# Second message layer of a sorted graph kernel: node blocks read from SBUF by a register's offset instead of from a table in DRAM

**Trace summary.** How to read it: one execution, slowest core, us unless ns; L and a number is a source line. 1 busy time by engine, 2 the same in 40 slices (tenths; PEclk the granted TensorE clock), 3 DMA queues, 4 the chain that set the end, 5 groups by cost and what they waited for, 6 DMA issues and landing times.

```text
span 3461.3 us, 68734 instructions
## 1 busy us (share of the span) xinstructions
PE 2703.5 (78%) x11106; PEld 1569.9 (45%) x11106; DVE 2313.7 (67%) x4997; ACT 2047.9 (59%) x6541; POOL 2238.1 (65%) x1670
## 2 busy tenths in 40 slices
PE   1488888888888887968888778877887888788825
PEld 1244444444444444744444444444444444444415
DVE  6088888888888886336666666666666666666726
ACT  2544444444444442347777777777777777777713
POOL 0077777777777774017777777777777777777720
PEclk9999999999999998569999999999999999999955
DMA  4644444444444444039999999999999999999996
GB/s 110 199 101 111 113 110 111 113 110 111 113 110 110 113 110 50 14 71 177 177 183 187 180 181 179 180 179 182 181 177 178 178 180 181 178 179 180 178 194 155
DMA packets 470975, 504.05 MB, mean 146 GB/s; under 512 B 122196, under 2 KB 451297, under 8 KB 470809
## 3 DMA queue, kind: packets, MB, share of 16 engines
q0 software_dynamic: 159744, 272.74, 47.4%
q1 hardware_dynamic: 278444, 176.24, 21.4%
q10 hardware_dynamic: 32746, 54.66, 5.1%
HBM read 257.16 MB, written 271.82 MB: 153 GB/s over the span
## 4 chain that ended last, share of the span: by engine, by line
SPq 36%; issue 12%; DMA 5%; PE 4%; DVE 1%; POOL 1%; ACT 1%; ACTq 0%; DVEq 0%; POOLq 0%
SPq L508 8%; SPq L519 7%; SPq L522 7%; SPq L509 4%; SPq L520 4%; SPq L523 4%; DMA sums<-acc,where 2%; PE pq L625 2%; PE pw L625 2%; DMA x_sb<-sums 1%; DMA one<-ids 1%; POOL sums L614 1%; SPq L374 1%; DMA acc<-sums 0%; PE pq L657 0%
## 5 line engine op out<-in xcount | busy, mean ns | idle before, releaser
L614 POOL DMA_INDIRECT sums<-acc,where x832 | 1319.8, 1586 | 650.8 <-issue 399.5
L603 POOL DMA_INDIRECT one<-table,one x832 | 917.6, 1103 | 427.3 <-issue 191.7
L914 ACT ACTIVATE two<-st,sh_r 128x160 f32<-128x160 f32 x2496 | 866.9, 428 | 26.4
L625 PE MATMUL pq<-acc,one 128*128 128x481 f32 x1664 | 872.3, 608 | 4.7 <-ACT acc L926 4.0
L625 PE MATMUL pq<-two,one 128*125 128x449 f32 x1664 | 686.2, 555 | 5.3 <-DVE two L1205 5.3
L625 PE MATMUL pq<-one 125*128 125x160 f32 (+1 forms) x1666 | 326.9, 347 | 344.9 <-DMA one<-table 172.0
L625 PE MATMUL pw<-fc,hT 64*128 64x192 f32 (+1 forms) x3328 | 428.6, 377 | 156.8 <-DVE two L1205 156.0
L625 PEld LDWEIGHTS pq<-one 125*128 125x128 f32 (+1 forms) x1666 | 271.8, 217 | 502.5 <-DMA one<-table 475.6
L625 PEld LDWEIGHTS pw<-fc,hT 64*128 64x128 f32 x3328 | 287.9, 196 | 375.5 <-DVE two L1205 191.0
L625 PEld LDWEIGHTS pq<-two,one 128*125 128x125 f32 x1664 | 296.7, 188 | 291.6 <-issue 283.7
L1217 DVE COPY acc<-pq 128x481 f32<-128x481 f32 x208 | 136.8, 658 | 422.0 <-PE pq L625 294.0
(11 more groups left out here) (198 smaller groups left out, 3192.9 us busy)
## 6 DMA issues: line engine op xcount, KB each, us to landing
one<-ids SPq DMA_DIRECT2D x416, 128.0 KB
one<-table SPq DMA_DIRECT2D x416, 80.0 KB
one<-ordered SPq DMA_DIRECT2D x416, 64.0 KB
ordered<-in_edge_attr ACTq DMA_DIRECT2D x200, 125.0 KB
sums<-sT ACTq DMA_DIRECT2D x200, 117.2 KB
acc<-sums SPq DMA_DIRECT2D x14, 1050.0 KB
one<-table,one POOLq DMA_INDIRECT x832
sums<-acc,where POOLq DMA_INDIRECT x832
```

The costliest lines, as they stand in the source:

```text
L603: pool.indirect_dma_start(gath[:, u % SL, t * F:(t + 1) * F], None, table0, bass.IndirectOffsetOnAxis(ap=i_ap, axis=0)).then_inc(gathered[ ...
L614: pool.indirect_dma_start(sums[t], bass.IndirectOffsetOnAxis(ap=where[:, u % DEEP, t:t + 1], axis=0), agg[:, u % DEEP, t, 0:MW], None, com ...
L625: return nc.tensor.matmul(o, l, r, start=start, stop=stop)
L914: last = nc.scalar.activation(gsh[:, u2 % 2, t, m * F:(m + 1) * F], xs[:, u2 % 2, t, :], ACT.Copy, scale=sh_r[:, bass.ds(s2 * (T * 3) + (t ...
```

**Old kernel.**

| | us |
|---|---|
| median of 3 runs | 3457.43 (3453.32 to 3461.56) |
| profiled execution, its own time | 3463.13 |
| its span | 3461.3 |
| PE / DVE / ACT / POOL busy in the span | 2703.5 / 2313.7 / 2047.9 / 2238.1 |
| first indirect send of layer 2 (`sums<-acc,where`) starts | 1543.63 |
| stretch 1700 to 3300 (layer 2): PE / DVE / ACT / POOL busy | 1288.18 / 1037.64 / 1223.84 / 1191.26 |
| same stretch: granted TensorE clock, DMA share, GB/s | 0.93, 1.01, 180 |

**Computes.**

```python
s = node_feature[:, :64];  v = node_feature[:, 64:].reshape(N, 32, 3)
s = s @ W_nl0;  v = jnp.einsum('nmi,mk->nki', v, W_nl1)
sh1 = SQRT3 * edge_attr / norm(edge_attr)
w = relu(edge_feature @ W_fc1) @ W_fc2          # 224 numbers of each edge
xs = s[dst];  xv = v[dst]                       # gather of the node rows
tp = concatenate([w0*xs, w3*dot(xv, sh1), w1*xs*sh1, w2*xv, w4*cross(xv, sh1)])   # 480 numbers
agg = jax.ops.segment_sum(tp, src, num_segments=N) / 32
# then linear maps of agg, gates, residual and layer norm
```

**Patch.**

`table1`, its store and its loads go. TensorE loads two registers a step from the new table `xoff_i`, and its gather matmuls read the node block straight from `x_sb`, where ScalarE had put it before. SyncE loads one register for a piece and takes both addresses from it by shift and multiply. `same` is built in the same step as `hotT`, right behind it, and kept in six buffers; `hotT` moves to another place. The ids are then free after that step.

```diff
@@ -132,9 +128,10 @@
 
 
         blk125 = sb("blk125", [128, NPIECE])
-        start_i = sb("start_i", [1, NPIECE], I32)
-        start64_i = sb("start64_i", [1, NPIECE], I32)
-        sorted_f = sb("sorted_f", [1, 1])
+
+        place_i = sb("place_i", [1, NPIECE], I32)
+        base64_i = sb("base64_i", [1, 1], I32)
+        xoff_i = sb("xoff_i", [1, NPIECE], I32)
         accoff_i = sb("accoff_i", [1, NPIECE], I32)
         flag_i = sb("flag_i", [1, 1], I32)
         at = sb("at", [EP, 2, CH], I32)
...
@@ -179,11 +176,10 @@
         rows = cut(one, 4584, 128, UN, T * ROWW)
         msg = cut(two, 0, 128, 2, T, MC)
 
-        same = cut(one, 0, 128, 2, T, TILE)
-        hotT = cut(one, 1024, BN, 2, T, TILE)
-        ef = cut(one, 2048, 128, DEEP, PARTS, 2 * EF)
-        idb = one[:, 2816:2816 + DEEP * STEP].bitcast(I16).rearrange("p (d h w) -> p d h w", d=DEEP, h=PARTS)
-        xblk = cut(one, 4352, 128, DEEP, PARTS, F)
+        same = cut(one, 0, 128, UL, T, TILE)
+        hotT = cut(big_st, 2 * T * F, BN, 2, T, TILE)
+        ef = cut(one, UL * STEP, 128, DEEP, PARTS, 2 * EF)
+        idb = one[:, UL * STEP + 768:UL * STEP + 768 + DEEP * STEP].bitcast(I16).rearrange("p (d h w) -> p d h w", d=DEEP, h=PARTS)
         gsh = cut(two, 0, 128, 2, T, 3 * F)
         msg1 = cut(big_acc, 0, 128, DEEP, T, MC)
         agg = cut(big_acc, DEEP * T * MC, 128, DEEP, T, MC)
...
@@ -500,36 +495,27 @@
             n1 = PIECE * EF
 
             def edge_loads(s, u, turn):
-                if is_step(s):
-                    if not before(s, DEEP):
-                        sp.wait_ge(ef_turned, s - (DEEP - 1))
-                    sp.sem_inc(passed[0], 1)
-                    for h in range(PARTS):
-                        first = sp.value_load(start64_i[0:1, bass.ds(s * PARTS + h, 1)], min_val=0, max_val=2 * E + STEP)
-                        sp.dma_start(ef[:, u % DEEP, h, :],
-                                     flat64[bass.ds(first * EF, n1)].rearrange("(p w) -> p w", p=128)).then_inc(ef_in[u % DEEP], 16)
-                s2, u2, turn2 = back(s, u, turn, 2)
-                if is_step(s2):
-                    d = u2 % DEEP
-                    if not before(s2, DEEP):
-                        sp.wait_ge(matched, s2 - (DEEP - 1))
-                        sp.wait_ge(expanded, s2 - (DEEP - 1))
-                    sp.sem_inc(passed[0], 1)
-                    for h in range(PARTS):
-                        first = sp.value_load(start_i[0:1, bass.ds(s2 * PARTS + h, 1)], min_val=0, max_val=E)
-                        sp.dma_start(idb[:, d, h, :],
-                                     flat_ids[bass.ds(first * 2, PIECE * 2)].unsqueeze(0).to_broadcast([128, PIECE * 2])).then_inc(ids_in[d], 16)
-                        off = sp.value_load(accoff_i[0:1, bass.ds(s2 * PARTS + h, 1)], min_val=0, max_val=(NB - 1) * MW)
-                        sp.dma_start(xblk[:, d, h, :],
-                                     table1[bass.ds(off * (TSTRIDE // MW), TB)].rearrange("(p w) -> p w", p=128)).then_inc(xblk_in[d], 16)
+                d = u % DEEP
+                if not before(s, DEEP):
+                    sp.wait_ge(ef_turned, s - (DEEP - 1))
+                sp.sem_inc(passed[0], 1)
+                at_ = [place(s, h) for h in range(PARTS)]
+                for h in range(PARTS):
+                    sp.dma_start(ef[:, d, h, :],
+                                 flat64[bass.ds((at_[h] >> 5) * EF + base64, n1)].rearrange("(p w) -> p w", p=128)).then_inc(ef_in[d], 16)
+                if not before(s, DEEP):
+                    sp.wait_ge(matched, s - (DEEP - 1))
+                for h in range(PARTS):
+                    sp.dma_start(idb[:, d, h, :],
+                                 flat_ids[bass.ds((at_[h] >> 5) * 2, PIECE * 2)].unsqueeze(0).to_broadcast([128, PIECE * 2])).then_inc(ids_in[d], 16)
 
             sp.wait_ge(added, NPIECE)
             sp.wait_ge(s_ef, 16 * UN * NB)
-            sp.wait_ge(s_cleared, 16 * T * (2 * NB + 1) + 16)
+            sp.wait_ge(s_cleared, 16 * T * (2 * NB + 1))
             sp.wait_ge(s_efok, 1)
             sp.wait_ge(s_idsw, 32)
-            sp.wait_ge(s_table[1], 32 * NG)
-            turns(edge_loads, sp, UL, NSTEP, 2)
+            base64 = sp.value_load(base64_i[0:1, 0:1], min_val=0, max_val=(E + STEP) * EF)
+            turns(edge_loads, sp, UL, NSTEP, 0)
 
 
             for t in range(T):
...
@@ -721,7 +707,7 @@
                             pe.wait_ge(taken, s4 * 3)
                         else:
                             pe.wait_ge(taken_last, s4)
-                    mm(pp[:, t % 2, :], same[:, u4 % 2, t, :], msg1[:, u4 % DEEP, t, :]).then_inc(summed, 1)
+                    mm(pp[:, t % 2, :], same[:, u4, t, :], msg1[:, u4 % DEEP, t, :]).then_inc(summed, 1)
                 if is_step(s4):
                     sums_of(0)
...
@@ -743,14 +729,13 @@
                     sums_of(2)
 
                 if is_step(s1):
-                    d = u1 % DEEP
-                    pe.wait_ge(xblk_in[d], uses(u1, turn1) * (16 * PARTS))
+                    block_ = [pe.value_load(xoff_i[0:1, bass.ds(s1 * PARTS + h, 1)], min_val=0, max_val=(NB - 1) * F) for h in range(PARTS)]
                     pe.wait_ge(spread, s1 + 1)
                     if not before(s1, 1):
                         pe.wait_ge(xcopied, s1)
                     pe.wait_ge(relued, min(s + 1, NSTEP) if isinstance(s, int) else s + 1)
                     for t in range(T):
-                        last = mm(px[:, t, 0:F], hotT[:, u1 % 2, t, :], xblk[0:BN, d, t % 2, :])
+                        last = mm(px[:, t, 0:F], hotT[:, u1 % 2, t, :], x_sb[:, bass.ds(block_[t % 2], F)])
                     last.then_inc(expanded, 1)
                 if is_step(s4):
                     sums_of(3)
...
@@ -820,8 +805,9 @@
                                        pa[0:BN, j % 2, 0:2 * (ws + F)].rearrange("p (i w) -> p i w", i=2)[:, :, 0:96]).then_inc(s_ev[k], 1)
                     if aside and j >= GB - 3:
                         aside(j - (GB - 4))
-                act.wait_ge(s_ev[k], g * (2 * GB) + 2 * GB)
-                spread_start(act, block_of(k, g), group_of(staging, g, F), s_table[k])
+                if k == 0:
+                    act.wait_ge(s_ev[0], g * (2 * GB) + 2 * GB)
+                    spread_start(act, block_of(g), group_of(staging, g, F), s_table)
 
             def finish_group(k, g, aside=None):
                 first = before(g, 1)
...
@@ -1118,9 +1103,9 @@
             dve.wait_ge(s_tab, 1)
             link(stt(start_f, steps[0:1, :], float(PIECE), banks[0:1, 0, 0, 0:NPIECE], ALU.mult, ALU.add))
             link(ts(start_f, start_f, float(E), None, ALU.min))
-            ts(sorted_f[:, :], flag_i[:, :], 0.5, float(E + STEP), ALU.is_lt, ALU.mult)
-            link(cp(start_i[:, :], start_f))
-            ts(start64_i[:, :], start_f, sorted_f[:, 0:1], None, ALU.add)
+            ts(base64_i[:, :], flag_i[:, :], 0.5, float((E + STEP) * EF), ALU.is_lt, ALU.mult)
+            stt(place_i[:, :], start_f, 32.0, banks[0:1, 1, 0, 0:NPIECE], ALU.mult, ALU.add)
+            ts(xoff_i[:, :], banks[0:1, 1, 0, 0:NPIECE], float(F), None, ALU.mult)
             ts(accoff_i[:, :], banks[0:1, 1, 0, 0:NPIECE], float(MW), None, ALU.mult)
             ts(blk125[:, :], banks[:, 1, 0, 0:NPIECE], -float(BN), None, ALU.mult)
             link(cp(pre[:, :], pz[0:EP, 0, 0:NB]))
...
@@ -1228,14 +1213,6 @@
                         a = X[:, :, o:o + V]
                         return bass.AP(tensor=a.tensor, offset=a.offset, ap=[a.ap[0], a.ap[1], (192, n), (1, V)])
 
-
-                    dve.wait_ge(ids_in[d], uses(u2, turn2) * (16 * PARTS))
-                    if not before(s2, 2):
-                        dve.wait_ge(summed, s2 * T - T)
-                    there = idb[:, d, :, :].rearrange("p h (e j w) -> p h j e w", j=2, w=2)[:, :, :, :, 0]
-                    here = src_f[:, bass.ds(s2 * T, T)].rearrange("p (j h) -> p h j", j=2).unsqueeze(3).to_broadcast([128, PARTS, 2, TILE])
-                    tt(same[:, b, :, :].rearrange("p (j h) e -> p h j e", j=2), there, here, ALU.is_equal).then_inc(matched, 1)
-
                     dve.wait_ge(scaled, s2 + 1)
                     if not before(s2, 1):
                         dve.wait_ge(mixed, s2)
...
@@ -1259,6 +1236,12 @@
                     there = idb[0:BN, d, :, :].rearrange("p h (e j w) -> p h j e w", j=2, w=2)[:, :, :, :, 1]
                     node = blk125[0:BN, bass.ds(s * PARTS, PARTS)].unsqueeze(2).unsqueeze(3).to_broadcast([BN, PARTS, 2, TILE])
                     tt(hotT[:, u % 2, :, :].rearrange("p (j h) e -> p h j e", j=2), there, node, ALU.is_equal).then_inc(spread, 1)
+
+                    if not before(s, UL):
+                        dve.wait_ge(summed, s * T - (UL - 1) * T)
+                    there = idb[:, d, :, :].rearrange("p h (e j w) -> p h j e w", j=2, w=2)[:, :, :, :, 0]
```

(21 more changed lines are left out.)

**Forecast.** Layer 2 was taken as bound by full DMA engines and SyncE; 208 steps falling from 8.52 to 7.85 us give 139 us, plus 3 us for the store: 3457 - 142 = 3315 us, 8 in 10 between 3250 and 3400.

**Effect.** The kernel now needs 3.1% less time.

The changed kernel took 3348.35 us (median of 4 runs, 3342.14 to 3351.12), the kernel before 3455.38 us beside it: a ratio of 0.9686 (95% interval 0.9664 to 0.9707), 107 us less. It was timed again later: 3344.17 us against 3456.42 us, 0.9674 (0.9650 to 0.9698). The profiled execution took a span of 3349.4 us, 111.9 us less than before.

What follows compares the result with a forecast made beforehand.

Steps and rivals of the forecast that it cites:

- two full resources: Layer 2: the DMA engines at 101% together, and SyncE, whose address loads and issues make up 62% of the chain.
- a third of the packets of queue 1: Layer 2: node-block loads, 256 of 768 packets a step; removal saves 0.76 us, leaving the DMA engines 7.8 us.
- 1.6 and 1.2 us: SyncE, layer 2: time a step of the removed L522 with L523, and of the removed address load L519.
- under 6 us a step: SyncE, layer 2: its need after losing two of six transfers and four of six address loads, so it drops out.
- 7.85: Layer 2: forecast step in us after the change, down from 8.52, worth 139 us over 208 steps.
- the predicted list: Layer 2 floors named for a step: DMA engines 7.8 us, GpSimd's sends 7.4 us, TensorE about 7.8 us.
- GpSimd's own floor: Layer 2: four sends a step at 1.55 + 0.30 us each need 7.4 us.
- TensorE's floor: Layer 2: a 6.56 us step plus 1.2 us for two new register loads, about 7.8 us.
- The feared case: Layer 2: TensorE's loads before the `hotT` wait cost over 1 us each; step about 8.7 us, kernel 3495 us; slower 0.05.
- the vanished store: Start of layer 2: the table store, off the long stretch, goes; a few us, counted as 3 us.

**Why the prediction was right in its direction and size, and where a term was off.**

**The main cause.** The change made the kernel 107 us faster (3455.38 to 3348.35 us), above all because it took two of six transfer issues and four of six address loads a step from SyncE, whose stream of instructions had paced the 208 steps of layer 2. That gave 98 of the 112 us by which the traces differ, and the vanished wait for the table most of the rest. In the trace before, SyncE waited 2.8 us in 1600 us. In the one after it waits 698.2 us in 1500 us. With four address loads and two issues of 640 bytes added to the changed kernel, and no other traffic, the time was back at 3466.84 us, the same as the kernel before on that chip (3466.51 us, ratio 0.9993). That it is the same to 0.3 us is chance: the steps were 8.64 us, longer than the 8.52 us before, and the layer started earlier. That the stream alone can hold a step of over 8.5 us is what the run shows.

**The traffic was not the cause.** The prediction named two full resources, SyncE and the DMA engines at a share of 101%, and took the sum from the second: a third of the packets of queue 1, which carries SyncE's loads, gone, so 7.8 us a step in place of 8.52. With both 80 KB loads a step put back, but their addresses taken from registers that were loaded already, the kernel took 3366.98 us (ratio 0.9701 beside the changed kernel's 0.9686), SyncE still had 2.6 us of slack a step, and the engines moved 190 GB/s. That is more than the 180 GB/s at which the share had read 1.01. Taking the share of 101% for a full resource was the step that misled: the share is a sum of packet times, and those stretch and shrink. In 1700 to 3100 us the indirect sends took 74.4% of the engines' time for 94220 packets before (177 ns of one engine each), and 70.2% for 99248 with the traffic put back (158 ns). The Trainium skill ("Perfetto Trace Analysis", "Identifying the Most-Contended Engine") calls the occupancy of the DMA engines misleading; the runs here bear that out, with a share of 0.99 at 190 GB/s after a share of 1.01 at 180 GB/s. Its section "What 'DMA-bound' means" names the issuing sequencer as a thing of its own that can bind, when its track is solid DMA slices. Here it was full too, but more with address loads than with issues: in the trace before, the loads (L508, L519, L522) are 40.4% of the chain of waits, the issues (L509, L520, L523) 22.0%.

**SyncE's relief was larger than its parts said.** The prediction added up 1.6 and 1.2 us and had SyncE under 6 us a step afterwards. It now works 8.06 - 3.75 = 4.3 us, 4.2 us less than 8.52. The shares of the chain were diluted: its first 11 us, of 43, ran over a transfer, VectorE and TensorE and not over SyncE.

**The step fell to 8.06 us, not 7.85.** The floor that it met was not on the predicted list. A send may not start until the one before it on its own sum table has landed, a median of 7.2 us after its issue, and the four tables were too few to hide that. With the sends of odd steps going to a second set of tables the kernel took 3265.51 us, 7.63 us a step, and GpSimd had only its pauses of 0.30 us. With 112 KB of edge features a step taken out of the traffic it took 3360.93 us, ratio 0.9682, no different. GpSimd's own floor was sized a little low, at 7.4 us from the shortest send: a send took 1.60 us on average, and four of them with their pauses are 7.6 us. The rest of the 8.06 us, some 0.44 us, is the wait. The trace before already held a sign, and the prediction passed over it. What GpSimd waited for there, 1700 to 3300 us:

```profile
POOL sums L614 <- DVE where L1280: 120.7, 62, 3.1
POOL sums L614 <- DMA sums<-acc,where: 104.6, 128, 2.4
```

In the changed kernel, 1700 to 3200 us, the first is gone and the second has stayed:

```profile
POOL sums L600 <- DMA sums<-acc,where: 119.6, 182, 2.1
```

**TensorE.** Its two register loads were put at 1.2 us and TensorE's floor at 7.8 us. The loads cost it 0.75 us a step. Taken out, with the matmuls reading fixed offsets, they give 16.5 us in all (3344.17 to 3327.72 us), 0.08 us a step, as waits for landings take up the rest. A floor of 7.8 us was too high: with the second set of tables the step was 7.63 us, both register loads in place. The feared case, a step of 8.7 us from loads of over 1 us each, did not come about.

**The start of the layer was under-sized.** 3 us were forecast for the vanished store, and the first send came 17.8 us earlier (1543.6 to 1525.8 us). SyncE no longer waits for the table. Before, it stood still for it until its first load at 1501.68 us (its line in the waits of 1500 to 3320 us; total, times, longest):

```profile
SPq L531 <- DMA table<-x_sb: 189.7, 1, 189.7
```

Now it issues the first loads while layer 1 ends (1368.84 us) and the next at 1496.38 us. From the last gather of layer 1 to the first send of layer 2 the kernel before took 198.3 us and the changed one 179.5 us. With SyncE's loads and issues put back, but no table to wait for, it took 181.2 us, so the wait for the table made nearly all of the difference.

**The sum.** Forecast 139 us for the steps and 3 us for the start, 142 us. Measured in the traces 98.0 us and 17.8 us, less 3.9 us at the end, 111.9 us; in the timed runs 107 us. That the forecast of 3315 us came within 1% of the time is partly luck. The 7.85 us of a step stood for two floors that turned out not to hold, that of the DMA engines and that of TensorE, both at 7.8 us; the one that did, the landing, happened to lie only 0.2 us above them, and the start gave 15 us more than forecast. The direction did not need luck: SyncE was named as full, and the change relieved it.

**Still open.** With two more address loads a step on SyncE, between the features and the ids, the kernel took 3326.72 us, ratio 0.9615 (0.9594 to 0.9636), against 0.9674 and 0.9686 for the changed kernel. So packing two addresses into one register brought nothing beyond what removing the table's loads had brought; the later ids even seem to help. That they change how the ids' transfers meet the sends is a guess that no run tested. Nor is it known how much of the gain of the second set of tables comes from the wait that it removes, and how much from its sends falling on twice as many rows of DRAM.

**What to carry to other kernels.**

When a DMA share near 1 and an issuing engine that never waits stand side by side, look at the issuing engine first, and put its instructions back without their traffic. In this kernel the share said little: the same bytes a step were moved faster once the issuer was relieved. Price the next floor by the dependences too, not by busy times alone: a transfer that must land before its successor starts gives a period of at least its landing time, here 8.06 us with landings of 7.2 us. And a register load on an engine that has slack can cost far less than its own duration: 0.08 us a step for 0.75 us here.

**What the runs showed of the hardware.**

SyncE's register loads have no fixed price. In the kernel before, while the pipeline filled (DMA share 0.32 in 1512 to 1530 us), the chain shows each address load in the same two short pieces (start, us), the load itself and the arithmetic behind it; L523 and L520 are the issues:

```profile
1515.48 0.27 SPq L522
1515.78 0.15 SPq L522
1516.19 0.33 SPq L523
1516.57 0.27 SPq L519
1516.87 0.15 SPq L519
1517.28 0.33 SPq L520
```

From issue to issue that is 1.09 us, and 7.0 us for a step. In the full pipeline (share 1.01), where the step took 8.52 us, issues stayed at 0.33 us and arithmetic at 0.15 us, while the loads grew. The loads of L522 alone (count, then min/median/max in ns), first while the pipeline filled, then in 1700 to 3300 us:

```profile
L522 SPq TENSOR_LOAD <-accoff_i x7: 267/268/273, 1508.8 to 1529.2; - x7
L522 SPq TENSOR_LOAD <-accoff_i x370: 263/388/993, 1699.3 to 3268.9; - x185
```

The DMA share does not explain this by itself. With all the traffic put back into the changed kernel (share 0.99, 190 GB/s) the median was 300 ns:

```profile
L482 SPq TENSOR_LOAD <-place_i x346: 262/300/978, 1701.1 to 3097.1; - x173
```

With SyncE's instructions put back (share 0.92) the median of that load was 492 ns. What stretches it is not shown; in the kernels with the longer medians SyncE went from issue to issue without a pause. The Trainium skill ("DMA: Bandwidth & Descriptors", "Latency and other measured facts") gives a floor of about 600 ns for a `tensor_load`. The loads here lie under that floor, with a median of 268 ns while the pipeline fills and 388 ns in the full one, and only the slowest, up to 993 ns, lie above it.

The second surprise is the landing of an adding indirect transfer: a median of 7.2 us in the changed kernel, and 6.9 us on the second set of tables, where a send waits for the landing of two steps before and not of one. The DMA engines moved 170 GB/s in 1700 to 3100 us of the changed kernel, and 179 GB/s with two sets of tables.
